# Routing by largest-eight instructions, moments by aggregates, and fillers between the first products

**Profiler page.** One profiled execution on the slowest core, in us unless ns is written; L12 is line 12 of the kernel. 1 busy time (PEld: TensorE's weight loads), 2 busy tenths in 40 slices (PEclk: granted clock), 3 DMA queues, 4 the chain that ended last, 5 costly groups with the idle time before them and its releaser, 6 DMA issues.

```text
span 225.0 us, 4431 instructions; the slowest of 8 cores (221.4 to 225.0 us)
## 1 busy us (share of the span) xinstructions
PE 198.9 (88%) x1488; PEld 179.7 (80%) x1488; DVE 181.2 (81%) x615; ACT 107.3 (48%) x265; POOL 100.3 (45%) x106
## 2 busy tenths in 40 slices
PE   6358999899898989999999999999975958899993
PEld 4357898789787788988999999999974735799992
DVE  2596789758959887897889989989879786399983
ACT  2275673584062242755567575657541000177561
POOL 5346269585141162758684637144440121133440
PEclk9656999999969999999999999999999695999999
DMA  6899003230030031010000000000000000000000
GB/s 124 241 314 303 35 0 99 92 93 0 3 94 2 0 95 49 3 47 0 3 0 3 3 0 3 0 0 4 0 0 0 3 1 0 0 4 0 0 3 23
DMA packets 5240, 9.25 MB, mean 41 GB/s; under 512 B 698, under 2 KB 1850, under 8 KB 5218
## 3 DMA queue, kind: packets, MB, share of 16 engines
q1 hardware_dynamic: 4930, 8.87, 13.9%
q10 hardware_dynamic: 288, 0.10, 0.3%
HBM read 8.84 MB, written 0.13 MB: 40 GB/s over the span
## 4 chain that ended last, share of the span: by engine, by line
PE 65%; DVE 21%; ACT 4%; issue 4%; POOL 2%; DMA 1%; DVEq 0%; ACTq 0%; POOLq 0%
PE bank L396 60%; PE bank L1244 3%; DVE hid L1063 2%; DVE h_buf L1096 2%; DVE gw L906 2%; DMA x<-in_x 1%; PE bank L523 1%; ACT s_buf L1057 1%; DVE gates L634 1%; DVE x L1256 1%; POOL rstd L507 1%; ACT hid L1187 1%; DVE xn L496 1%; DVE w_lo L1279 1%; DVE x_own L1256 1%
## 5 line engine op out<-in xcount | busy, mean ns | idle before, releaser
L396 PE MATMUL bank<-xT_hi,w_hi 128*128 128x256 f32 x184 | 56.4, 306 | 4.7 <-DVE w_lo L1279 2.9
L396 PE MATMUL bank<-xT_lo,w_hi 128*128 128x256 f32 x184 | 52.5, 286 | 0.0
L396 PE MATMUL bank<-xT_hi,w_lo 128*128 128x256 f32 x184 | 52.4, 285 | 0.0
L1187 ACT ACTIVATE hid<-bank,cols 128x256 f32<-128x256 f32 x96 | 39.1, 474 | 15.3 <-PE bank L396 15.2
L1209 POOL TENSOR_TENSOR h_lo<-hid,h_hi 128x512 fp32r<-128x512 f32 x21 | 28.0, 1333 | 39.7 <-DVE h_hi L1199 39.7
L396 PEld LDWEIGHTS bank<-xT_hi,w_hi 128*128 128x128 f32 x184 | 35.7, 194 | 8.6 <-DVE w_lo L1279 3.0
L396 PE MATMUL bank<-h_hi,w_hi 128*128 128x256 f32 x140 | 41.3, 295 | 0.0
L396 PE MATMUL bank<-h_lo,w_hi 128*128 128x256 f32 x140 | 39.5, 282 | 0.0
L396 PE MATMUL bank<-h_hi,w_lo 128*128 128x256 f32 x140 | 39.5, 282 | 0.0
L396 PEld LDWEIGHTS bank<-xT_hi,w_lo 128*128 128x128 f32 x184 | 35.8, 195 | 0.0
L396 PEld LDWEIGHTS bank<-xT_lo,w_hi 128*128 128x128 f32 x184 | 35.7, 194 | 0.1
(11 more groups left out here) (173 smaller groups left out, 371.6 us busy)
## 6 DMA issues: line engine op xcount, KB each, us to landing
raw<-in_w SPq DMA_DIRECT2D x16, 256.0 KB, 2.7
rows<-in_rows SPq DMA_DIRECT2D x1, 772.5 KB, 10.6
...
```

What stands on the lines that cost most here:

```text
L396: return nc.tensor.matmul(dst, lhsT, rhs, start=start, stop=stop)
L1187: nc.scalar.activation(half_of(hid[:, G % 4, :], k), half_of(UP[G % 2], k), ACT.Silu, bias=cols[:, t:t + 1]).then_inc(m_silu, 1)
```

**Old kernel.**

| what | before |
|---|---|
| median of three runs | 228.9 us (226.45 to 229.08) |
| the profiled execution's own time | 226.79 us |
| its span on the slowest core | 225.0 us (cores 221.4 to 225.0) |
| TensorE busy | 198.9 us, 88% |
| VectorE busy | 181.2 us, 81% |
| ScalarE busy | 107.3 us, 48% |
| GpSimd busy | 100.3 us, 45% |
| chain that ended last | TensorE 65%, VectorE 21%, ScalarE 4%, GpSimd 2% |

**Reference program.**

```python
x = x + 0.5 * _L0_ffn_ref(_layernorm(x), ...)   # 8 experts of 176, top 2
x = x + _L0_attn_ref(_layernorm(x), ...)        # gated linear scan, layer norm
x = x + 0.5 * _L0_ffn_ref(_layernorm(x), ...)
x = x + 0.5 * _L1_ffn_ref(_layernorm(x), ...)   # 8 experts of 512, top 2
x = x + _L1_attn_ref(_layernorm(x), ...)        # spiking attention, layer norms
x = x + 0.5 * _L1_ffn_ref(_layernorm(x), ...)
...
scores = x @ w_gate                             # in _L0_ffn_ref
topk_scores, topk_idx = jax.lax.top_k(scores, K)
topk_probs = jax.nn.softmax(topk_scores, axis=-1)
gating = jnp.sum(jax.nn.one_hot(topk_idx, E) * topk_probs[..., None], axis=-2)
hidden = jax.nn.silu(jnp.einsum('bsd,edm->ebsm', x, w_g)) * jnp.einsum('bsd,edm->ebsm', x, w_u)
y = jnp.einsum('bse,ebsd->bsd', gating, jnp.einsum('ebsm,emd->ebsd', hidden, w_d))
```

**Change tried.** The router takes the eight largest numbers of each 128 by 8 tile, sorted, with one instruction, and their places with another; the two picks are made by comparing the places with a row of expert numbers. Nine VectorE steps stand where seventeen stood, some with one instruction for each 128 tokens. The mean and variance come from an aggregating instruction for each statistics tile and one addition of epsilon. Twelve more steps of fillers, three matmuls each, stand between the first products, and one filler step of the last normalisation waits for a later step than before. The tables of all four engines are new in full; their first lines are shown.

```diff
-MOMENTS = [(f"moment {k}", 1) for k in range(MOM)]
-NORM_STEPS = [("stats", T), *MOMENTS, ("norm", T), ("split", 1)]
-FIRE_NORM_STEPS = [("stats", T), *MOMENTS[:5], ("split", 1), *MOMENTS[5:]]
+NORM_STEPS = [("stats", T), ("moments", T + 1), ("norm", T), ("split", 1)]
+FIRE_NORM_STEPS = [("stats", T), ("moments", T + 1), ("split", 1)]
 NORM_V, FIRE_NORM_V = ends([*NORM_STEPS, ("end", 0)]), ends([*FIRE_NORM_STEPS, ("end", 0)])
-ROUTER = [["logits", "best", "best's places", "their ranks", "highest rank", "pick", "rest", "second", "gap",
-           "second's places", "their ranks", "highest rank", "pick 2", "unlike", "both picks", "leaned", "gates"]] * 2
+ROUTER = [["logits", "best 0", "best 1", "gap", "place 0", "place 1", "picks", "leaned", "gates"]] * 2
 ROUTER[0] = ROUTER[0] + ["turned lo"]
-ROUTER_AFTER = {9: 8, 14: 13, 15: 14}
+ROUTER_AFTER = {2: 1, 4: 2, 5: 3}
-IDLE_START, IDLE_NEXT, IDLE_STEP = 20, 3, 5
+IDLE_START, IDLE_NEXT, IDLE_STEP, IDLE_EARLY = 20, 3, 5, 12
 IDLE = [[(0, "k side 5"), (0, "decayed q"), (0, "gated"), (0, "add"), (1, "q side 0"), (1, "k side 2"), (1, "k side 4"),
          (1, "k side 5"), (1, "k side 6")],
-        ["stats", "moment 4"], ["bias 0", "stats 0", "stats 1", "moment 4", "scale"],
-        ["bias", "stats", "moment 4", "scale", "shift"], ["stats", "moment 2", f"moment {MOM - 1}"]]
+        ["stats", "moments"], ["bias 0", "stats 0", "stats 1", "moments", "scale"],
+        ["bias", "stats", "moments", "scale", "shift"], ["stats", "moments", "norm"], [""] * IDLE_EARLY]
...
 TENSOR_ORDER = in_order("""
-    norm.0:0 route.0:0 up0.0:0-1 norm.1:0 route.0:1 up0.0:2-3 spread0.0:0 route.1:0 spread0.0:1 up0.0:4-5 spread0.0:2
-    up0.0:6-9 down0.0:0 turn.0:0 spread0.0:3 up0.0:10 up0.1:0 route.1:1 spread0.0:4 up0.1:1 down0.0:1 up0.1:2
...
+    idle.5:0-1 norm.0:0 route.0:0 idle.5:2-5 up0.0:0 idle.5:6 up0.0:1 norm.1:0 up0.0:2 route.0:1 up0.0:3 route.1:0
+    idle.5:7 spread0.0:0 up0.0:4 spread0.0:1 up0.0:5 idle.5:8 spread0.0:2 idle.5:9 up0.0:6-8 spread0.0:3 up0.0:9
+    down0.0:0 idle.5:10 spread0.0:4 up0.0:10 up0.1:0 down0.0:1-2 spread0.0:5 up0.1:1-2 down0.0:3-5 idle.5:11 up0.1:3
...
 VECTOR_ORDER = in_order("""
-    norm.0:0-6 norm.1:0-2 norm.0:7 norm.1:3-4 wgate.0:0-1 norm.0:8 route.0:0-3 norm.1:5 route.0:4-8 split0.0:0
-    route.0:9 norm.1:6 route.0:10-12 norm.1:7 route.0:13-15 split0.0:1 route.0:16 up0.0:0-1 norm.1:8 route.0:17
...
+    norm.0:0-1 wgate.0:0 norm.1:0-1 wgate.0:1 norm.0:2-3 split0.0:0 route.0:0-1 norm.1:2 route.0:2-4 up0.0:0
+    route.0:5-8 norm.1:3 up0.0:1 split0.0:1 route.0:9 up0.0:2 down0.0:0 route.1:0 up0.0:3-4 down0.0:1 up0.0:5
...
 GPSIMD_ORDER = in_order("""
-    norm.0:0 split0.0:0 turn.0:0 norm.1:0 split0.0:1-2 split1.0:0 down0.0:0-1 turn.0:1 split1.0:1-3 down0.0:2
+    norm.0:0 turn.0:0 norm.1:0 split0.0:0-1 down0.0:0 split0.0:2 split1.0:0-1 down0.0:1-2 split1.0:2-5 turn.0:1
...
-        def moments(dve, k, s, base, st, mo, w, eps, more=0):
-
-
-            me, mo_, qe, qo = st[:, 0:w, 1], st[:, 0:w, 4], st[:, 0:w, 2], st[:, 0:w, 5]
-            total, diff, sq, mean, diff2, var = (mo[:, q, 0:w] for q in range(MOM))
-            V = nc.vector
-
-            dve.wait_ge(s, base + (0, 0, 0, 1, 2, 5 + more)[k])
-            if k == 0:
-                ins = V.tensor_tensor(total, me, mo_, ALU.add)
-            elif k == 1:
-                ins = V.tensor_tensor(diff, me, mo_, ALU.subtract)
-            elif k == 2:
-                ins = V.scalar_tensor_tensor(out=sq, in0=qe, scalar=P * eps, in1=qo, op0=ALU.add, op1=ALU.add)
-            elif k == MEAN:
-                ins = V.tensor_scalar(mean, total, 0.5, None, ALU.mult)
-            elif k == 4:
-                ins = V.scalar_tensor_tensor(out=diff2, in0=diff, scalar=0.25, in1=diff, op0=ALU.mult, op1=ALU.mult)
-            else:
-                ins = V.scalar_tensor_tensor(out=var, in0=sq, scalar=1.0 / P, in1=diff2, op0=ALU.mult, op1=ALU.add)
-            ins.then_inc(s, 1)
+        def moments(dve, s, base, st, mo, eps, n):
+
+            for q in range(n):
+                dve.wait_ge(s, base + q + 1)
+                nc.vector.bn_aggr(mo[:, q, :], st[:, q, :]).then_inc(s, 1)
+            dve.wait_ge(s, base + 2 * n)
+            nc.vector.tensor_scalar(mo[:, 0:n, 1], mo[:, 0:n, 1], eps, None, ALU.add).then_inc(s, 1)
+
+        def power(dst, mo):
+
+            return nc.gpsimd.tensor_tensor(dst, mo[:, :, 1], neg_half[:, 0:dst.shape[1]], ALU.pow)
...
-            elif step == "best":
-                ins = V.reduce_max(best, logit, axis=AX.X)
-            elif step in ("best's places", "second's places"):
-                ins = V.tensor_tensor(eq, values_, wide(value, E), ALU.is_equal)
-            elif step == "their ranks":
+                    ins = V.tensor_tensor(logits[:, c], sums, rows[:, R_GB:R_GB + E].unsqueeze(1).to_broadcast([P, T, E]), ALU.add)
+            elif step.startswith("best"):
+                t = int(step[-1])
+                ins = V.max(best[:, c, t, :], logits[:, c, t, :])
+            elif step == "gap":
+                ins = V.tensor_tensor(lean[:, c, 0], best[:, c, :, 0:2], best[:, c, :, 1::-1], ALU.subtract)
+            elif step.startswith("place"):
+                t = int(step[-1])
+                ins = V.max_index(place[:, c, t, :], best[:, c, t, :], logits[:, c, t, :])
+            elif step == "picks":
                 if r == 0:
                     dve.wait_ge(const_in, 16)
-                ins = V.tensor_tensor(eq, eq, rank, ALU.mult)
-            elif step == "highest rank":
-                ins = V.reduce_max(key, eq, axis=AX.X)
-            elif step in ("pick", "pick 2"):
-                ins = V.tensor_tensor(one_hot, eq, wide(key, E), ALU.is_equal)
-            elif step == "rest":
-                ins = V.scalar_tensor_tensor(out=rest, in0=pick, scalar=-3e38, in1=logit, op0=ALU.mult, op1=ALU.add)
-            elif step == "second":
-                ins = V.reduce_max(second, rest, axis=AX.X)
-            elif step == "gap":
-                ins = V.tensor_tensor(gap, best, second, ALU.subtract)
-            elif step == "unlike":
-                ins = V.tensor_tensor(unlike, pick, pick2, ALU.subtract)
-            elif step == "both picks":
-                ins = V.tensor_tensor(pick, pick, pick2, ALU.add)
+                four = [P, T, 2, E]
+                ins = V.tensor_tensor(picks[:, c, 0], expert.unsqueeze(1).unsqueeze(1).to_broadcast(four),
+                                      place[:, c, :, 0:2].unsqueeze(3).to_broadcast(four), ALU.is_equal)
             elif step == "leaned":
                 dve.wait_ge(done["scalar"], route_acts_before(r, (2, 1)) + 1)
-                ins = V.tensor_tensor(gate, unlike, wide(lean, E), ALU.mult)
+                ins = V.scalar_tensor_tensor(out=picks[:, c, 1], in0=lean[:, c, 1].unsqueeze(3).to_broadcast([P, T, 2, E]),
+                                             scalar=1.0, in1=picks[:, c, 0], op0=ALU.add, op1=ALU.mult)
             elif step == "gates":
+                first, second = picks[:, c, 1, :, 0, :], picks[:, c, 1, :, 1, :]
                 if m == 0:
                     if r < HALVES:
 
                         dve.wait_ge(set_up, 3)
                     twice = [P, T, 2, E]
                     ins = V.tensor_tensor(gates[:, c].rearrange("p t (two q) -> p t two q", two=2)[:, :, :, 0:E],
-                                          gate.unsqueeze(2).to_broadcast(twice), pick.unsqueeze(2).to_broadcast(twice), ALU.add)
+                                          first.unsqueeze(2).to_broadcast(twice), second.unsqueeze(2).to_broadcast(twice), ALU.add)
                 else:
-                    ins = V.tensor_tensor(gate, gate, pick, ALU.add)
+                    ins = V.tensor_tensor(gate_of[:, c], first, second, ALU.add)
...
+            elif step == "moments":
+                for q in range(3 * T):
+                    dve.wait_ge(v, FIRE_V[f"stats {q // 3}"] - 2 + q % 3)
+                    nc.vector.bn_aggr(amom[:, c, q, :], astats[:, c, q, :]).then_inc(v, 1)
+                dve.wait_ge(v, FIRE_V["stats 1"] + 3 * T)
+                nc.vector.tensor_scalar(amom[:, c, :, 1], amom[:, c, :, 1], EPS, None, ALU.add).then_inc(v, 1)
...
+            if i == 5:
+                if k == 0:
+                    pe.wait_ge(idle_set, 1)
+                keep_busy(SCAN[0], IDLE_NEXT)
+                return
```

More of the change, by code:

```diff
@@ L58 @@
 C_RANK = C_ID + P
-C_OWN = C_RANK + T * E
+C_OWN = C_RANK + E
 C_GATE = C_OWN + HALVES
@@ L135 @@
                                            for what in ("k side", "q side", "decay k", "decay q")],
-                "decayed k", "decayed q", "state", "gated", "stats", *[name for name, _ in MOMENTS], "add"]
-SCAN_V = [ends([(step, {"state": T - c, "stats": T, "add": T}.get(step, 1)) for step in SCAN_STEPS_V]) for c in (0, 1)]
-FIRE_STEPS = [("bias 0", 1), ("stats 0", 3), ("bias 1", 1), ("stats 1", 3), *MOMENTS, ("scale", 3 * T), ("shift", 3 * T),
```

(91 more changed lines are left out.)

81 lines of the change are left out of this document (33 added, 48 removed).

**Estimate beforehand.** VectorE's router chain, with TensorE at half clock, was taken to bound the opening, and TensorE elsewhere. Opening 3.5, scans 1, VectorE's relief 1 and tail 0.5 us make six, from 228.9 to 222.9, stated as 222.8 us; range 218.5 to 227.5.

**After the run.** Change in run time: -4.1%.

The kernel with the change took 218.56 us (median, 217.86 to 219.8) against 228.14 us (226.45 to 229.08) before: a ratio of 0.959, 95% interval 0.952 to 0.967. The profiled execution took 218.88 us.

What follows compares the result with a forecast made beforehand.

Steps and rivals of the forecast that it cites:

- The opening: From 9.50 to 18.00 us: shorter router chain, gates parted from GpSimd's work and fillers lifting the clock give 3.5 us.
- the parting of the router's last operation (gates) from GpSimd's work: In the opening: the new order moves weight splitting and may part gates from GpSimd's work, perhaps 1 us.
- The count of eight VectorE operations fewer per route: In the router: eight VectorE operations fewer per call, 150 to 200 ns each on the chain, about 1.5 us, first route.
- Fillers that lift the clock: Between the opening's first products: fillers lift TensorE's clock for part of the stretch, up to 1.5 us, 1 us net.
- The feared opposite: In the opening: 36 fillers at half clock delay first products by 7 us, making 233 us; slower by over 2%: 0.04.
- The scans: Around the two scans: shorter moments and routing give 1 us.
- 146 to 172 us: In this late stretch, where TensorE has 2.3 us unused, the relief of VectorE gives 1 us.
- The tail: At the kernel's end: the tail's normalisations give 0.5 us.

**Why the prediction was right in its direction and wrong in its parts.**

**The main cause.** The kernel went from 228.1 to 218.6 us because the new order tables let TensorE use the shorter router and moment instructions. Neither does it alone. The new instructions in the old tables took 226.5 us (ratio 0.993); the new tables with the old instructions and the fillers took 239.9 us (1.052); both together, without the fillers, 218.3 us (0.959). About 8 of the 9.6 us thus appear only when the tables are put on top of the instructions, and none of it is the fillers'.

**Direction and size.** Faster by over 2% was forecast, with 222.8 us as the likeliest; it was 4.1%. The time fell at the very edge of the forecast range, 218.5 to 227.5 us. The size was short by 4 us, and the sum reached its figure by other terms than the real ones. That the direction came out was in part luck: a term that was worth nothing and terms that were too large stood beside others that were far too small.

**The opening, counted as 3.5 us.** From the first transposes to the first gates it went from 10.8 to 6.1 us, 4.7 us less; at the end of the first expert block 4.0 us were left. The router's chain was the right place. The new instructions in the old tables gave 2.9 us there, where 1.5 had been counted for them on the first route. Some 2.2 us of that are another term of the sum, the parting of the router's last operation (gates) from GpSimd's work, counted together with the moved weight splits as perhaps 1 us. Before, gates took 2.33 to 2.37 us on six cores, ending with a weight split on GpSimd, and 0.18 us on the other two. With the new instructions in the old tables it took 0.18 to 0.19 us on all. The count of eight VectorE operations fewer per route was two too high: the traces show 11 instructions where there were 17.

**Fillers that lift the clock, counted as 1 us net.** This step failed. On the slowest core the clock did rise, from 0.50 to 1.00 between 9.5 and 18 us. But with the fillers taken out again (0.72 there) the kernel took 218.3 us, and put alone into the kernel before they left it at 228.2, though some cores then had the full clock through the opening. With them the first gates come 1.0 us earlier (12.5 against 13.5 us), and by the end of the first expert block (52.3 and 52.4 us) it is gone. TensorE has waits after it that can take the difference up (busy for 18.6 of the 22 us from 31 to 53 us on one core), and the fillers behind the gates take time of their own; which of the two it was is not shown. The feared opposite, fillers that push the first products back and make 233 us, did not come either: with and without them the time is the same.

**The scans, counted as 1 us from shorter moments and routing.** They gave 3.1 us (20.5 to 17.4), but nothing of it by the instructions: in the old tables they left the stretch at 20.5 us. At the same full clock the old tables took 20.1 us and the new ones 17.4; the few tenths left go with the clock, 0.92 on most cores before and 1.00 on most after. The tables gave the rest. With the scans' own steps alone put in the new order, the cores at full clock took 18.8 us, so about half of the lead is in that order, and half in how scans and expert blocks are interleaved. The traces show the first chunk's expert block ending at 31.1 us instead of 36.1, and its scan starting early; that this start is the second half was not tested by itself.

**146 to 172 us, counted as 1 us from VectorE's relief.** This step failed: the third expert block, in which that stretch lies, went from 55.0 to 54.8 us, and with the new instructions in the old tables it even took 55.6. Less work on VectorE did not shorten it.

**The tail, 0.5 us.** The spiking block gave 1.0 us and the last expert block 0.3. With the old tables the same instructions took 0.8 us more in the spiking block than before, but at a lower clock (0.70 to 0.83 against 0.75 to 0.91): cores at 0.83 took 19.5 to 19.6 us, and 19.7 to 19.9 before.

**The step that failed in the whole.** The sum priced the instructions at about 4 us and the order at 1 us of the opening. It is the other way about: 1.7 us and some 8. Even the 1.7 us are hardly more than the end of the collision: on the two cores of the kernel before that were spared it, TensorE started its last sum at 218.7 and 217.9 us, and with the new instructions in the old tables at 219.6 in the median. New tables in the early half alone (up to the second expert block) are worth 5.2 us at the last sum, in the late half alone 2.1, and 1.5 more only with both. Why the old tables cannot use the shorter steps is a reading of the tables and traces, not a test: each engine runs its list in order, and a step that is ready early still stands behind the ones that the old list puts ahead of it.
